# The residual of a feed-forward product: products of two rounded parts against the identity, or transposes of the float tile

## The diff under test

The residual is added with transposes of the float ELU tile `yb`, which accumulate in the bank, two per node tile; the two-part products against `ident_r` are gone. The bias goes into the whole bank with one product of 512 columns; for that the bias table holds b2 twice, which adds a third split on GpSimd ahead of the remaining weight splits. Since `yb` is now read by the down step of the first graph, the last unit's exponential, which overwrites it, waits for that step.

```diff
-        bias = sb("bias", [P, 2, O], F32R)
+        bias = sb("bias", [P, 3, O], F32R)
...
             def ffn_down(b, half):
                 if b == 0 and half == 0:
-                    pe.wait_ge(bias_made, 2)
+                    pe.wait_ge(bias_made, 3)
...
                     for k in range(KC):
-                        for part in oh:
-                            mm(to[:, tt * O + k * P:tt * O + (k + 1) * P], part[:, k, cols(t)], ident_r[:, :],
-                               start=False, stop=False, skip_group_check=True)
-                    last = mm(to[:, cols(tt, O)], pick[:, 0:1].broadcast_to([P, P]), bias[:, 0, :], start=False, stop=True, skip_group_check=True)
-                last.then_inc(down_psum, 1)
+                        mm(to[:, tt * O + k * P:tt * O + (k + 1) * P], yb[:, k, cols(t)], ident[:, :], is_transpose=True,
+                           start=False, stop=False, skip_group_check=True)
+                mm(to[:, :], pick[:, 0:1].broadcast_to([P, P]), bias[:, 0:2, :].rearrange("p s o -> p (s o)"), start=False, stop=True,
+                   skip_group_check=True).then_inc(down_psum, 1)
...
             def messages(b, t):
-                mm(to[:, 0:O], pick[:, 0:1].broadcast_to([P, P]), bias[:, 1, :], ...)
+                mm(to[:, 0:O], pick[:, 0:1].broadcast_to([P, P]), bias[:, 2, :], ...)
...
             def elu_exp(n, k):
-                    act.wait_ge(bias_made, 2)
+                    act.wait_ge(bias_made, 3)
...
+                if n == LAST:
+                    act.wait_ge(down_psum, k + 1)
                 part, sums, _, _ = elu_part(n, k)
                 nc.scalar.activation(part, sums, ACT.Exp).then_inc(elu_exped, 1)
...
             def split_bias(k):
+                src = bias_f[k // 2]
                 pool.wait_ge(ld_const, 16 * 6)
-                ts(bias[0:2, k, :], bias_f[k], 1.0, 1.0, ALU.mult, ALU.mult).then_inc(bias_hi, 1)
+                ts(bias[0:2, k, :], src, 1.0, 1.0, ALU.mult, ALU.mult).then_inc(bias_hi, 1)
                 pool.wait_ge(bias_hi, k + 1)
-                tt(bias[32:34, k, :], bias_f[k], f32(bias[0:2, k, :]), ALU.subtract).then_inc(bias_made, 1)
+                tt(bias[32:34, k, :], src, f32(bias[0:2, k, :]), ALU.subtract).then_inc(bias_made, 1)
...
             split_bias(1)
+            split_bias(2)
```

More of the change, by code:

```diff
@@ L531, in messages @@
                     split3(to[:, :], cut(h2, ALL, k, cols(t)), cut(WmT, ALL, k), k == 0, False)
-                mm(to[:, 0:O], pick[:, 0:1].broadcast_to([P, P]), bias[:, 1, :], start=False, stop=True, skip_group_check=True).then_inc(lin_psum, 1)
+                mm(to[:, 0:O], pick[:, 0:1].broadcast_to([P, P]), bias[:, 2, :], start=False, stop=True, skip_group_check=True).then_inc(lin_psum, 1)
             def gather(b, t):
```

## The program it belongs to

```python
def layer0(enc_inputs, adj, W_heads, a_heads, W_out, a_out, w1, b1, w2, b2, ln_gamma, ln_beta):
    h = elu(gat_heads(enc_inputs, adj, W_heads, a_heads))      # 4 heads of 256
    out = gat_heads(h, adj, W_out[None], a_out[None])[:, 0]
    out = elu(out)
    ffn = jnp.maximum(out @ w1 + b1, 0.0) @ w2 + b2
    y = ffn + out                                              # the residual of this case
    mu, var = jnp.mean(y, -1, keepdims=True), jnp.var(y, -1, keepdims=True)
    return (y - mu) / jnp.sqrt(var + 1e-5) * ln_gamma + ln_beta

def layer1(x, adj, W, b):                                      # messages between neighbours
    mi = jnp.einsum('bkd,od->bko', x, W[:, :256])
    mj = jnp.einsum('bkd,od->bko', x, W[:, 256:])
    return adj.sum(axis=1)[None, :, None] * (mi + b) + jnp.einsum('ij,bjo->bio', adj, mj)

# x: [16, 512, 256]
x = x + layer0(relu(layernorm(x)), ...)
x = x + layer1(relu(layernorm(x)), ...)
```

## Baseline

| What | Value |
|---|---|
| Measured time, median of 3 runs | 209.21 us (209.18 to 209.28) |
| The profiled execution's own time | 209.36 us |
| Span of its slowest core | 207.6 us |
| Spans of the 8 cores | 205.6 to 207.6 us |
| Granted TensorE clock, mean | 0.975 (0.973 on one core) |
| Busy: TensorE, VectorE, ScalarE, GpSimd | 91%, 73%, 67%, 43% |
| TensorE busy in 160 to 170, 170 to 180, 180 to 190 us | 10.00, 9.81, 10.00 us |
| VectorE busy in the same stretches | 8.88, 6.82, 8.71 us |
| Identity products, mean of the main and of the remainder part | 248 and 274 ns (16 of each) |
| Bias products of the down step | 8, mean 334 ns |
| One bias split on GpSimd (38.27 to 39.56 us) | 1.29 us |

### Its profile

How to read it: one execution, slowest core, us unless ns; L and a number is a source line. 1 busy time by engine, 2 the same in 40 slices (tenths; PEclk the granted TensorE clock), 3 DMA queues, 4 the chain that set the end, 5 groups by cost and what they waited for, 6 DMA issues and landing times.

```text
span 207.6 us, 3720 instructions; the slowest of 8 cores (205.6 to 207.6 us)
## 1 busy us (share of the span) xinstructions
PE 188.0 (91%) x1260; PEld 169.8 (82%) x1260; DVE 152.0 (73%) x400; ACT 138.1 (67%) x287; POOL 89.0 (43%) x129
## 2 busy tenths in 40 slices
PE   1259856999999999999999999999999999999993
PEld 1235844879899899998989989899999997999793
DVE  4789999478977936678879576658675976887443
ACT  3199795938998986899959958561798157314300
POOL 5542507944632635679355562420662532122000
PEclk9999996699999999999999999999979999999999
DMA  5989720030000000000000000300000000000023
GB/s 135 244 236 285 113 103 5 0 101 2 3 0 0 2 3 2 0 3 0 0 0 3 0 0 5 103 0 3 0 0 3 0 0 0 3 0 2 3 91 113
DMA packets 7515, 8.12 MB, mean 39 GB/s; under 512 B 700, under 2 KB 6600, under 8 KB 7496
## 3 DMA queue, kind: packets, MB, share of 16 engines
q1 hardware_dynamic: 7496, 7.88, 14.0%
HBM read 6.83 MB, written 1.05 MB: 38 GB/s over the span
## 4 chain that ended last, share of the span: by engine, by line
PE 80%; DVE 10%; ACT 4%; DMA 3%; issue 1%; SPq 1%; DVEq 0%; ACTq 0%
PE bank L335 22%; PE bank L337 21%; PE bank L336 21%; PE bank L414 8%; DMA p<-L_gnn_W_heads 3%; DVE q L1134 2%; PE bank L559 2%; PE bank L513 2%; DVE mask L1320 1%; ACT xa L704 1%; PE bank L523 1%; PE bank L388 1%; PE bank L423 1%; DVE p L1166 1%; PE bank L394 1%
## 5 line engine op out<-in xcount | busy, mean ns | idle before, releaser
L1134 DVE CUSTOM_DVE_ANT_0 q<-mask,bank,some 128x512 f32<-128x512 bf16 x40 | 27.8, 742 | 6.7 <-PE bank L394 4.1
L1170 DVE TENSOR_TENSOR pT_lo<-bank,pT_hi 128x512 fp32r<-128x512 f32 x40 | 26.0, 682 | 7.3 <-ACT pT_hi L695 7.1
L764 ACT ACTIVATE p<-p,nm 128x512 f32<-128x512 f32 x40 | 28.5, 723 | 0.3 <-DVE nm L1153 0.3
L695 ACT ACTIVATE pT_hi<-bank 128x512 fp32r<-128x512 f32 x40 | 22.2, 599 | 8.8 <-PE bank L414 8.1
L1552 POOL TENSOR_SCALAR yb<-yb 128x512 f32<-128x512 f32 x20 | 12.3, 625 | 35.5 <-ACT yb L786 35.5
L335 PE MATMUL bank<-pT_hi,Wh_hi 128*128 128x512 f32 x64 | 26.4, 413 | 0.0
L1557 POOL TENSOR_TENSOR h_lo<-yb,h_hi 128x512 fp32r<-128x512 f32 x14 | 17.9, 1294 | 19.0 <-ACT h_hi L695 19.0
L337 PE MATMUL bank<-pT_hi,Wh_lo 128*128 128x512 f32 x64 | 25.5, 398 | 0.0
L336 PE MATMUL bank<-pT_lo,Wh_hi 128*128 128x512 f32 x64 | 25.5, 398 | 0.0
L414 PE MATMUL bank<-ident,p 128*128 128x128 f32 x144 | 20.7, 287 | 3.2 <-DVE p L1166 2.5
L742 ACT ACTIVATE p<-q,f1col 128x512 f32<-128x512 f32 x32 | 21.0, 718 | 2.1 <-DVE g L1134 2.1
(11 more groups left out here) (205 smaller groups left out, 580.9 us busy)
## 6 DMA issues: line engine op xcount, KB each, us to landing
p<-L_gnn_W_heads SPq DMA_DIRECT2D x4, 256.0 KB, 6.5
p<-adj SPq DMA_DIRECT2D x2, 512.0 KB, 10.4
xb<-x SPq DMA_DIRECT2D x2, 512.0 KB, 8.6
p<-L_gnn_W_out SPq DMA_DIRECT2D x1, 1024.0 KB, 16.6
xa<-x SPq DMA_DIRECT2D x2, 256.0 KB, 3.8
y<-L_gnn_w SPq DMA_DIRECT2D x2, 256.0 KB, 12.4
xa<-L_gnn_W SPq DMA_DIRECT2D x1, 512.0 KB, 9.7
p<-x SPq DMA_DIRECT2D x1, 512.0 KB, 3.9
```

The lines of the kernel that those rows point to most:

```text
L695: return nc.scalar.activation(out_ap, in_ap, ACT.Copy)
L764: nc.scalar.activation(p[:, t, :], p[:, t, :], ACT.Exp, bias=nm[:, n % 2, t:t + 1], accum_out=rsum[:, t:t + 1]).then_inc(unit_exp, 1)
L1134: nc.vector.tensor_tensor_reduce(out=q[:, t, :], in0=mask[:, t, :], in1=psum("row", n)[:, :], scale=some[:, t:t + 1], scalar=-3e38, op0=AL ...
L1170: tt(pT[1][:, jt, :], psum(tr_step(n), jt)[:, :], f32(pT[0][:, jt, :]), ALU.subtract).then_inc(probs_lo, 1)
```

## A guess before measuring

The prediction took TensorE to bound the kernel from 160 to 190 us. Residual 1.4 us plus bias 0.4 us made 1.8 us; less 0.3 us taken off, it forecast 207.7 us, range 207.2 to 208.7 us.

## Measured

Change in run time: -0.88%.

The changed kernel took 207.36 us (median; 209.19 us for the kernel before beside it). The ratio is 0.9912 with a 95% interval of 0.9890 to 0.9933, which is 1.8 us less, between 1.4 and 2.3 us. One of the four runs (226.77 us) had four cores at a lower granted clock; it is left out of the ratio, and without it the median is 207.28 us.

A forecast was written before the change was run, and what follows sets the result against it.

The forecast's parts named there:

- What bounds the kernel there: From 160 to 190 us, TensorE was claimed to set the pace, busy nearly all the time.
- The residual's term: Eight node tiles: four identity products (0.39 us) become two float transposes (0.22 us), gaining 0.17 us each, 1.4 us in all.
- The bias's term: Four banks: two bias products of 0.17 us become one over 512 columns at 0.24 us, gaining 0.4 us in all.
- The 0.3 us taken off: Ahead of the new nodes' transposes at 169.5 us: ScalarE finished only about 0.4 us earlier, so 0.3 us might not arrive.
- The new wait and the third split: Exponential's wait stands behind products TensorE does earlier anyway; GpSimd's third bias split, about 1.3 us, should be absorbed in idle time.
- The rival, dearer transposes or a lower clock: Alternating costs over 0.11 us a transpose, or the clock halves around them, giving 209.9 us; chance of slower 0.05.

## Review

### Why the prediction was right in its total and wrong in its terms

**The main cause.** The gain is TensorE time in the residual, and the halved number of its 128-column instructions is what brings it. With the transposes alone, and the bias left as it was, the kernel took 207.33 us (ratio 0.9911); with the whole change 207.36 us (ratio 0.9912, 209.19 us before). Replacing the transposes by two rounded products, which leaves out the remainder, gave 207.48 us. Ordinary float products of the same tile, which show four rows where two are issued, gave 209.41 us against 209.45 us before. In TensorE's rows two instructions in place of four save 0.22 us per node tile, 1.8 us in eight. Their number counts because products of 128 columns start 0.11 us apart, nearly as far as the 0.12 us of products twice as wide.

**What bounds the kernel there: right.** The prediction held that TensorE sets the pace from 160 to 190 us, so that its time would arrive at the end. This is the changed kernel in windows (each engine's busy time and instructions, then granted clock and DMA):

```profile
160.00:190.00 30.00, 29.82 (x221) 28.05 (x220) 24.99 (x72) 13.74 (x28) 10.07 (x19) 1.00 0.01 1
```

TensorE is still busy for 29.82 of 30 us (29.81 us before). Read from starts, a down step takes 2.18 us in place of 2.64 us (medians of the cores), 1.8 us in four, which matches the 1.8 us measured.

**The residual's term: mechanism right, size too small.** The prediction priced four products at 0.39 us and two transposes at 0.22 us, and gained 0.17 us per tile, 1.4 us. The first 256-wide product behind narrow ones starts its successor late. The prediction counted the delayed start behind the transposes in their price, but not the delayed start behind the rounded products in theirs: it read from the first residual product to the bias product, and the bias product's 0.17 us held the rest. Of two like products, one behind rounded 128-wide products takes 0.17 to 0.18 us to the next start and one behind its own kind takes 0.12 us. With that 0.05 us on the right side a tile gains 0.22 us, and eight gain 1.8 us.

**The bias's term: wrong.** The prediction turned two products of 0.17 us into one of 0.24 us and gained 0.4 us in four banks. With the bias change alone the kernel took 209.38 us, ratio 1.000 (interval 0.998 to 1.002). Twice the columns take twice the time: 512-wide products follow each other at 0.23 to 0.24 us, 256-wide ones at 0.12 us. What the merging seemed to save was the 0.05 us delay, and that moved to the next product: with the bias change alone the w2 product behind the first tile's residual took 0.18 us to the next start in place of 0.12 us. The Trainium skill, in "TensorE: Matmul & The Clock Gate", section "Back-to-back issue gap", gives a sustained spacing of about 131 ns for 512 columns and about 216 ns for the isolated gap. This case's rows are near the isolated figure (0.23 to 0.24 us from start to start) and far from the sustained one.

**The 0.3 us taken off: wrong.** The prediction feared that part of the first graph's saving would end in ScalarE's normalisation of the new nodes, done only 0.4 us ahead. With the change in the first graph's steps alone, the stretch from the first down step to the new nodes' transposes went from 10.94 to 10.02 us; with the change in the second's alone, the stretch behind them went from 23.21 to 22.32 us. ScalarE's timeline in the changed kernel shows why nothing is lost:

```profile
163.92 0.60 ACT L787 ACTIVATE yb<-bank 128x512 f32<-128x512 f32 x1 [2.85 <-PE bank L337]
...
167.16 1.10 ACT L833 ACTIVATE y<-xb,shift,rstd 128x256 f32<-128x256 f32 x2 [0.31 <-DVE shift L1096]
169.26 0.60 ACT L843 ACTIVATE h_hi<-bank 128x512 fp32r<-128x512 f32 x1 [1.00 <-PE bank L522]
```

The normalisation starts at 167.16 us, 0.84 us earlier than the 168.00 us of before. It waits for `shift`, which VectorE computes behind the statistics of the first graph's second down step. Before, these statistics waited for that step; in the changed kernel, which ends it earlier, they start without a wait (the first row is of before, the second of the changed kernel):

```profile
166.88 0.76 DVE L1085 BATCH_NORM_STATS2 stats<-bank 128x6 f32<-128x256 f32 x2 [0.44 <-PE bank L515]
166.04 0.75 DVE L1086 BATCH_NORM_STATS2 stats<-bank 128x6 f32<-128x256 f32 x2
```

The normalisation ends at 168.26 us, 0.30 us ahead of TensorE's transposes at 168.56 us; before, it ended at 169.10 us, 0.45 us ahead of those at 169.55 us. Slack that hangs on the same engine's output mostly moves with it. Some of it went, since VectorE's own work now sets that start; how much more these steps could shrink before TensorE waits there no run shows.

The terms were 1.4 + 0.4 - 0.3 = 1.5 us, against a measured 1.8 + 0 - 0. The first two errors are one and the same 0.05 us, eight times over: missed in the residual, booked in the bias. So the sum of 1.8 us of TensorE time was right for a reason, and not by luck. The 0.3 us had no counterpart, and it is the distance from the predicted 207.7 us to the measured 207.36 us.

**The new wait and the third split: right.** The last unit's exponential (163.92 us above) is released by the attention products, L337, and not by the down step. With the bias change alone, which has the third split, the kernel took 209.38 us and nothing is slower within its interval of 0.4 us. GpSimd's next wait, 2.38 us on the slowest core before, is 0.64 us on that of the changed kernel, so it took up the split's 1.3 us.

**The rival, dearer transposes or a lower clock: not seen.** A pair of transposes and the product behind it take 0.34 us, which at 0.12 us for the product is 0.11 us for each transpose, as the prediction read it from a series of four. The granted clock is 1.00, the 2.4 GHz level, from 160 to 190 us before and after. The Trainium skill says in "TensorE: Matmul & The Clock Gate", section "Part 4: PE-mode transpose", that the full clock does not engage for the transpose mode. Sixteen of them spread among w2 products did the clock no harm here. In the last unit's series of sixteen transposes, on the slowest core of the changed kernel, it was 0.50 from 156.4 to 157.0 us and 1.00 from 157.5 to 158.5 us, so it rose within the series; other products ran ahead of it, and no run shows a longer series.

### What to carry to other kernels

Price an instruction by the whole stretch from a like start to a like start, the delayed first product behind it included, for the old form as for the new one; otherwise a piece of its cost lands on its neighbour and seems to be saved twice. When an operand is held both as a float tile and as rounded parts and is only to be turned and added, transposes of the float tile halve the TensorE instructions, at 0.11 us for each that goes. Merging two products of 256 columns into one of 512 gains nothing where the time goes by columns.

### What the runs showed of the hardware beyond that

- An ordinary float product of 128 columns shows as two rows and takes about twice a transpose of the same operands. Two of them and the 256-wide product behind take 0.57 us, two transposes and that product 0.34 us; less 0.12 us for the product that is 0.45 against 0.22 us. Four rounded products and the product behind take 0.56 us, so a float product is no cheaper than two rounded ones.
- The first 256-wide product behind float transposes or float products starts the next one 0.20 us later, not 0.12 us; behind rounded 128-wide products it is 0.17 to 0.18 us. But the transposes' own stretch is shorter by about as much (0.14 us for two, where two rounded products take 0.18 us), so alternating between the two kinds eight times cost nothing extra.
- Narrow products cost by number and not by columns. Products of 128 columns start 0.11 us apart, and so do the degree products of only two columns (kernel before):

```profile
149.94 0.25 PE L559 MATMUL bank<-ones_r,adjT_hi 128*128 128x2 f32 x1
150.05 0.25 PE L559 MATMUL bank<-ones_r,adjT_lo 128*128 128x2 f32 x1
```

- The clock falls to the 1.2 GHz level around these two-column degree products, ahead of the changed code. Its mean from 150 to 160 us was 0.67 to 0.83 on the eight cores before and 0.66 to 0.83 after, so both levels of that mean occur in both kernels. Within the kernel before alone, the last unit's last transpose starts between 156.5 and 158.6 us on the eight cores. Parts that begin behind it are therefore compared better than whole spans of single cores.
